# A two-layer convolution kernel: preparation by channel quarters in a ring of five, shifted copies by transfer in that stage

### What does this kernel compute?

```python
# layer 0: a dynamic depthwise 7x7 convolution, its filters made from the image itself
g = group_norm(x, G=32)                                    # x: 16 x 512 x 64 x 64, float32
key = softmax(K_w @ g + K_b, over pixels)                  # 49 taps
filters = einsum('bcn,bnk->bck', g, key)                   # 512 channels x 49
filters = conv0_w @ filters + conv0_b                      # 1x1
filters = relu(layer_norm(filters) * ln_w + ln_b)
filters = conv1_w @ filters + conv1_b                      # 1x1
x = x + depthwise_conv_7x7(g, filters)
# layer 1: spectral mixing
f = fft2(group_norm(x))
x = x + real(ifft2(concat(einsum(f[:, :64], w1), 0, einsum(f[:, -64:], w2))))
```

### Which lines change?

The image is laid out by channel quarters (`quartered_images`): slot `q` of an image holds all pixels of 128 channels. The five slots of `xt` are a ring, `(4 b + q) % 5`, so the first quarter of the next image lies there while the last four of the present one are in use. Statistics, group mean, variance, scale and logits go quarter by quarter; the logits add up over the quarters. The transposed softmax is written back to `z`, and the gather runs after it, one quarter at a time with 128 columns instead of 512. A slot of the ring is loaded again when the gather of its quarter is done. In the preparation, and for the four steps after it, the four copies of `xs` are brought by four transfers (one per shift); from there on ScalarE and VectorE make them, as before. The rims are added after the copies, on all 128 partitions. The tables put 18 convolution steps into the preparation and 18 into the forward stretch.

```diff
-PERIOD, SPAN = 16, 26
+PERIOD, SPAN, LAST_SOONER = 16, 38, 7
 START = [PERIOD * _b for _b in range(IMGS)]
 READY = [_s + SPAN for _s in START]
-CONV_AT = (1, 11, 12, 13, 14, 15)
-LAST_CONV_AT = (16, 18, 20, 21, 23, 24, 25)
+READY[-1] -= LAST_SOONER
+CONV_AT = (7, 11, 13, 14)
+LAST_CONV_AT = (17, 23, 24, 25, 26, 27, 28, 29, 30, 31)
...
-PE_AT = {0: ["mean"], 1: ["var"], 2: ["logits0"], 3: ["logits1"], 4: ["logits2"], 5: ["logits3", "rims", "logit_bias"],
-         7: ["peer_max", "eturn0", "eturn1"], 8: ["gather0", "eturn2"], 9: ["gather1", "eturn3"], 10: ["gather2"],
-         11: ["gather3", "total"], 12: ["taps"], 13: ["conv0"], 17: ["ln_mean"], 19: ["ln_var"], 22: ["conv1"],
-         25: ["bias_fold"]}
+PE_AT = {2: ["mean0"], 4: ["var0"], 7: ["mean1"], 8: ["var1", "logits0"], 9: ["mean2"], 10: ["logits1"], 11: ["var2"],
+         12: ["mean3", "logits2"], 13: ["var3"], 15: ["logits3", "logit_bias", "rims"], 17: ["peer_max"],
+         18: ["eturn0", "eturn1", "eturn2", "eturn3", "total"], 19: ["gather0"], 20: ["gather1"], 21: ["gather2"],
+         22: ["gather3"], 23: ["taps"], 24: ["conv0"], 26: ["ln_mean"], 28: ["ln_var"], 32: ["conv1"], 39: ["bias_fold"]}
...
-PLACES = [("var", 0), ("rows", 0, 4), ("rows", 0, 11), ("columns", 0, 1), ("columns", 0, 6), ("pair", 1), ("pair", 1), ("mean", 1),
-          ("var", 1), ("rows", 1, 7), ("columns", 1, 2), ("columns", 1, 7), ("after", 1)]
+PLACES = [("pair", 0), ("pair", 0), ("pair", 0), ("mean", 0), ("var", 0), ("rows", 0, 4), ("rows", 0, 11),
+          ("columns", 0, 1), ("columns", 0, 6), ("pair", 1), ("pair", 1), ("pair", 1), ("mean", 1), ("var", 1), ("rows", 1, 7),
+          ("columns", 1, 2), ("columns", 1, 7), ("after", 1)]
+WIDE = EARLY + XR
...
     def load(self, sp, n):
         if n >= XR:
             sp.wait_ge(self.step_done, n - XR + 1)
-        src = self.x_steps[ORDER[n]].rearrange("p (q w) -> p q w", q=PAIRQ)
-        sp.dma_start(self.xs[0:QP, n % XR], src).then_inc(self.xs_in[n % XR], 16)
+        src = self.x_steps[ORDER[n]]
+        for k in range(COPIES if n < WIDE else 1):
+            dst = self.xs[QP * k:QP * (k + 1), n % XR].rearrange("p q w -> p (q w)")
+            sp.dma_start(dst[:, 0:PAIRQ * ERUN - k], src[:, k:]).then_inc(self.xs_in[n % XR], 16)
...
-            def next_image(b, m):
-
-                act.wait_ge(pe_step["taps"], TURNS * b + CHUNK * (m + 1))
-                if b + 1 < IMGS:
-                    load_x(act, b + 1, 1 + m)
+            def next_image(b, q):
+
+                act.wait_ge(pe_step["taps"], T * b + q + 1)
+                b_in, q_in = divmod(T * b + q + XSLOTS, T)
+                if b_in < IMGS:
+                    load_x(act, b_in, q_in)
...
             def logits(b, q):
...
-                first = b % 2
-                for c in range(CG // 4 * q, CG // 4 * (q + 1)):
+                for c in range(QCG):
                     for a in range(4):
                         part = slice(QTR * a, QTR * (a + 1))
                         for h in range(2):
-                            rhs = x[part, first:first + NCH, :, h, c, :].rearrange("p s i n -> p (s i) n")
-                            ins = mm(z_ps[TK * h:TK * h + TK, a], kws[part, c, :], rhs, start=c == 0, stop=c == CG - 1)
-                if q == 3:
-                    ins.then_inc(pe_step["logits"], 1)
+                            ins = mm(z_ps[TK * h:TK * h + TK, a], kws[part, QCG * q + c, :],
+                                     x[part, slot_of(b, q), c, h].rearrange("p i n -> p (i n)"),
+                                     start=q == 0 and c == 0, stop=q == T - 1 and c == QCG - 1)
+                ins.then_inc(pe_step["logits"], 1)
...
-            def gather(b, r):
-
-                pe.wait_ge(act_eturn, 4 * b + r + 1)
-                for k in range(CHUNK):
-                    pe.wait_ge(s_turn, TURNS * b + CHUNK * r + k + 1)
+            def gather(b, q):
+
+                pe.wait_ge(act_eturn, T * (b + 1))
+                pe.wait_ge(s_turn, TURNS * b + QCG * (q + 1))
+                for k in range(TURNS):
                     for h in range(2):
-                        ins = mm(taps_ps[TK * h:TK * h + TK, :], e_t[:, r % 2, P * k + TK * h:P * k + TK * (h + 1)],
-                                 x[:, visits(b)[r], k, h].rearrange("p c n -> p (c n)"),
-                                 start=r == 0 and k == 0, stop=r == 3 and k == CHUNK - 1)
-                    ins.then_inc(pe_step["taps"], 1)
+                        ins = mm(taps_ps[TK * h:TK * h + TK, P * q:P * (q + 1)], z[:, k, TK * h:TK * (h + 1)],
+                                 x[:, slot_of(b, q), :, h, k, :], start=k == 0, stop=k == TURNS - 1)
+                ins.then_inc(pe_step["taps"], 1)
```

More of the change, by code:

```diff
@@ L62 @@
 BR = 3
+PIECE = 4096
 XR, WR, ST = 4, 4, 3
-RIM_OPS = 3
-EDGE = 2 * KBLK + 2
+RIM_OPS = 2
+SIDES = 4
+EDGE = SIDES * KBLK + 2
 TK = 64
@@ L97, in order_steps @@
     order, slots, group = [], [], None
-    for s in range(READY[-1] + 1):
+    for s in range(READY[-1] + 2):
         free = s - START[-1] in LAST_CONV_AT if s >= START[-1] + PERIOD else s % PERIOD in CONV_AT
@@ L125 @@
[L125 to L130, removed]
@@ L133 @@
+IMAGE_AT = {START[-1] + 11: 0, START[-1] + 20: 1, START[-1] + 30: 2}
 UNITS = HW // P
@@ L198, in __init__ @@
         self.next = {name: 0 for name in ("load", "bands", "rim", "expand", "copy", "shift")}
+        self.next["copy"] = self.next["shift"] = WIDE
     def upto(self, name, last, step):
@@ L476, in prepare, with slot_of, wait_x, load_x @@
         NCONST, NDENSE = 16 * len(loads), 16 * len(dense_loads)
-        def x_loads(b, slot):
-            return b + 1 if slot in range(1, XSLOTS - 1) else b // 2 + 1
-        def load_x(eng, b, slot):
-            first = b % 2
-            eng.dma_start(xt[:, slot], x_pix[b, slot - first]).then_inc(x_in[slot], 16)
-        block = ctx.enter_context(nc.Block())
[L489 to L499, removed]
+        def slot_of(b, q):
+            return (T * b + q) % XSLOTS
+        def wait_x(eng, b, q):
+            eng.wait_ge(x_in[slot_of(b, q)], 16 * ((T * b + q) // XSLOTS + 1))
+        def load_x(eng, b, q):
+            eng.dma_start(xt[:, slot_of(b, q)], x_pix[b, q], max_dma_last_dim=PIECE).then_inc(x_in[slot_of(b, q)], 16)
+        block = ctx.enter_context(nc.Block())
+        def pieces_at(s, table, pieces):
+            found = []
+            for b in range(IMGS):
+                for at, names in sorted(table.items()):
+                    if START[b] + (LAST_AT.get(at, at) if b == IMGS - 1 else at) == s:
+                        found += [(pieces[name], b) for name in names]
+            return found
+        def known_steps(s, since):
+            return next((i for i, k in enumerate(ORDER) if since[STEPS[k][0]] > s), NSTEP) - 1
         @block.sync
@@ L519, in next_bands, with image_in @@
                 conv.upto("bands", min(last, (done + 1) // GSTEPS + BR - 1), lambda g: conv.load_bands(sp, g))
[L521 to L528, removed]
+            def image_in(i):
+                if i // 2:
+                    sp.wait_ge(pe_step["taps"], T * (IMGS - 1) + 1)
+                else:
+                    sp.wait_ge(pe_step["taps"], T * (IMGS - 1))
+                spectral.load_image(sp, conv, i)
             pieces = {"band_out": band_out, "bands_in": bands_in}
-            for i in range(IMGS - 1):
-                pieces[f"spectral{i}"] = lambda b, i=i: in_last(b, i)
             def step(n, work):
@@ L541, in step @@
                 next_bands(done[0])
[L543 to L546, removed]
+            load_x(sp, 0, 0)
+            sp.wait_ge(consts_in, NCONST)
+            for q in range(1, T):
+                load_x(sp, 0, q)
+            load_x(sp, 1, 0)
             sp.wait_ge(bandw_clear, 1)
@@ L676, in step @@
                     conv.evacuate(act, n)
-            def ahead(m):
-                conv.copy(act, m)
-                if m < ACT_SHIFTS:
-                    conv.shift_by_act(act, m)
-            act.wait_ge(x_in[NCH - 1], 16)
-            for dst, src in dense_loads:
-                act.dma_start(dst[:], src).then_inc(dense_in, 16)
-            schedule(step, pieces, ACT_AT, ("copy", COPY_AHEAD, ahead))
         @block.vector
@@ L763, in means_by_tile @@
                 settle()
-                for o in range(JW):
-                    v.tensor_copy(mean_sel[:, :, o], mean.rearrange("p (t c) -> p t c", c=PCH).unsqueeze(3).broadcast_to(
-                        [P, TPAIRS, PCH, EROWS])).then_inc(s_mean_sel, 1)
-                done(v.scalar_tensor_tensor(shifts[:, b % 2], mean, -1.0, scale, ALU.mult, ALU.mult))
-                done(v.tensor_tensor(c1r[:, b % 2], c1b[:], scale, ALU.mult))
+                for t in range(TPAIRS):
+                    pair = mean[:, PCH * t:PCH * (t + 1)]
+                    v.tensor_copy(mean_sel[:, t], pair.unsqueeze(1).unsqueeze(3).broadcast_to([P, COPIES * JW, PCH, EROWS])
+                                  ).then_inc(s_mean_sel, 1)
```

(59 more changed lines are left out.)

324 lines of the change are left out of this document (161 added, 163 removed).

### What did one profiled run look like?

How to read it: one execution, slowest core, us unless ns; L and a number is a source line. 1 busy time by engine, 2 the same in 40 slices (tenths; PEclk the granted TensorE clock), 3 DMA queues, 4 the chain that set the end, 5 groups by cost and what they waited for, 6 DMA issues and landing times. The chain is left out here.

```text
span 910.7 us, 21076 instructions; the slowest of 8 cores (887.9 to 910.7 us)
## 1 busy us (share of the span) xinstructions
PE 602.2 (66%) x9250; PEld 373.3 (41%) x9250; DVE 394.4 (43%) x756; ACT 329.5 (36%) x425; POOL 257.1 (28%) x430
## 2 busy tenths in 40 slices
PE   0188499459985996774284683567755677567645
PEld 0043454234643372452163462434433444345535
DVE  3748858434853271461421613233322324342217
ACT  0101104684246124763275472134433433334100
POOL 4000002640222023773543634133153314440000
PEclk9998588668675766665598695777877878979778
DMA  9844606941393528634649557999999989988658
GB/s 282 267 112 154 217 1 139 297 132 28 62 297 94 97 43 243 204 116 94 111 141 233 140 174 219 297 262 306 303 298 304 285 270 319 317 276 300 263 121 278
DMA packets 86484, 184.37 MB, mean 202 GB/s; under 512 B 48568, under 2 KB 66744, under 8 KB 77048
## 3 DMA queue, kind: packets, MB, share of 16 engines
q1 hardware_dynamic: 77032, 83.32, 34.6%
q10 hardware_dynamic: 9360, 99.70, 33.6%
HBM read 152.32 MB, written 30.68 MB: 201 GB/s over the span
## 5 line engine op out<-in xcount | busy, mean ns | idle before, releaser
L328 PE MATMUL conv_ps<-xs,ws 128*32 128x256 f32 x2048 | 174.7, 496 | 43.5 <-DMA ident<-in_ident 12.6
L285 ACT COPY xs<-xs 32x2512 f32<-32x2512 f32 x64 | 146.4, 2287 | 71.7 <-POOL xs L261 62.8
L304 DVE COPY xs<-xs 64x2504 f32<-64x2504 f32 x50 | 80.3, 1608 | 208.8 <-ACT xs L285 208.7
L328 PEld LDWEIGHTS conv_ps<-xs,ws 128*32 128x32 f32 x2048 | 75.3, 137 | 130.2 <-issue 74.7
L1460 PE MATMUL m_ps<-xt,xr 128*32 128x64 f32 x4224 | 80.2, 235 | 46.6 <-issue 44.3
L276 POOL TENSOR_TENSOR ws<-bands,ch_mask 128x256 f32<-128x256 f32 x128 | 86.9, 695 | 71.0 <-DMA bands<-band 71.0
L1460 PEld LDWEIGHTS m_ps<-xt,xr 128*32 128x32 f32 x4224 | 72.8, 120 | 59.3 <-issue 57.0
L706 DVE BATCH_NORM_STATS2 stats<-xt 128x6 f32<-128x256 f32 x256 | 84.8, 410 | 24.2 <-DMA xt<-in_x_pix 24.2
L253 POOL COPY xs<-rim 32x144 f32<-32x144 f32 x64 | 26.1, 408 | 239.6 <-DMA xs<-in_x_steps 239.4
L794 DVE STREAM_TRANSPOSE xt<-xt 128x1024 f32<-128x1024 f32 x64 | 73.0, 1206 | 0.0
L923 PE MATMUL z_ps<-xt,kws 32*64 32x512 f32 x1024 | 67.2, 679 | 4.3 <-DVE kws L748 4.3
(11 more groups left out here) (132 smaller groups left out, 675.2 us busy)
## 6 DMA issues: line engine op xcount, KB each, us to landing
xt<-in_wts ACTq DMA_DIRECT2D x31, 2048.0 KB, 12.3
xt<-in_x_pix ACTq DMA_DIRECT2D x11, 2048.0 KB, 14.2
xs<-in_x_steps SPq DMA_DIRECT2D x64, 315.0 KB, 6.2
y_rest<-stage SPq DMA_DIRECT2D x48, 256.0 KB, 5.7
xt<-in_x_pix SPq DMA_DIRECT2D x5, 2048.0 KB, 18.2
bands<-band SPq DMA_DIRECT2D x16, 512.0 KB, 14.0
spec<-xh SPq DMA_DIRECT2D x2, 2112.0 KB, 11.1
y_blk<-stage SPq DMA_DIRECT2D x16, 256.0 KB, 3.3
```

The lines of the kernel that those rows point to most:

```text
L285: self.nc.scalar.copy(self.xs[QP:2 * QP, n % XR, :, 0:ERUN - 1], self.xs[0:QP, n % XR, :, 1:ERUN]).then_inc(self.copied, 1)
L304: self.nc.vector.tensor_copy(self.xs[2 * QP:4 * QP, n % XR, :, 0:ERUN - 2], self.xs[0:2 * QP, n % XR, :, 2:ERUN]).then_inc(self.shifted, 1)
L328: ins = self.nc.tensor.matmul(self.ps[n % 2][QP * q:QP * (q + 1), part], lhs, rhs, start=s == 0, stop=s == 1)
```

### What were the times without the change?

| what | before |
|---|---|
| device time, median of 3 | 924.34 us (910.14 to 925.56) |
| the profiled execution's own time | 912.6 us |
| its span, slowest core | 910.7 us |
| spans of the 8 cores | 887.9 to 910.7 us |
| PE busy | 602.2 us (66%) |
| DVE busy | 394.4 us (43%) |
| ACT busy | 329.5 us (36%) |
| POOL busy | 257.1 us (28%) |
| DMA packets moved | 184.37 MB, mean 202 GB/s |

### What was predicted before the run?

TensorE's waits for whole images were taken to bound the preparation. Gains of 70 us, less charges of 8 (small chains), 10, 5 and 2 us, gave about 45 us off a profiled 912.6 us: 868 us, range 836 to 906 us.

### Faster or slower?

The kernel now needs 4.7% more time.

The changed kernel is slower. Its median is 951.08 us (948.02 to 952.5, 4 runs) against 917.24 us for the kernel before on the same chip; the ratio is 1.0467, with a 95% interval of 1.0407 to 1.0527. TensorE is busy 589.1 instead of 602.2 us, VectorE 380.4 instead of 394.4 and ScalarE 250.2 instead of 329.5 us; only GpSimd has more, 274.7 instead of 257.1 us. So what was added is mostly waiting.

The account below looks back on a forecast made before the run.

Parts of the forecast that it names:

- The first image sooner, 12 us: Preparation: with work by quarters, the first image's logits should end some 12 us sooner.
- Three periods lose the idle time of their load half, 30 us: Image periods: each of three loses most of TensorE's 13 us idle while the next image loads, a further 30 us.
- Six steps out of the preparation, 20 us: Preparation: six of 24 convolution steps leave it, at 3.64 us each, some 20 us gained.
- copies off the path, 8 us: Tail of the preparation: ScalarE's copy and the shift leave each step's path, perhaps 8 us gained.
- Transfers, a charge of 10 us: Preparation: wide steps' extra transfers, 71 us of transfer time, mostly fit beside other work; 10 us charged.
- The sum of 71 us of transfer time: Preparation: three more 315 KB pieces per wide step, 22 steps, 20.8 MB at 294 GB/s, take 71 us.
- Five steps to the forward stretch, 5 us: Forward stretch: five added steps mostly hide in TensorE's 22.84 us wait before the first spectral mean; 5 us remain.
- one to the mix, 2 us: Mix: one more convolution step there costs 2 us.
- The other side: Preparation: wide loads ahead of image quarters, 71 us paid against 50 gained, about 940 us; slower by over 2%: 0.08.

### Why was the prediction wrong?

**What the time came to.** The prediction was 868 us, 45 us faster. The kernel takes 951.08 us, 4.7% slower than before. The forecast put the gain into the image periods (12 and 30 us) and into a shorter tail (20 and 8 us), and charged, among other things, 5 us for steps moved to the forward stretch. The image periods gained 4.9 us in all. The tail is the main cause of the slower time: from the last softmax exchange to the last bias product of the preparation it takes 111.0 instead of 84.7 us, 26.3 us more where less was forecast. And the start of the forward stretch costs 14.6 us.

Three costs show. First, GpSimd adds the rims (the border values of a step's input) four steps ahead, and in front of the weight expansion, which lies two ahead; so each step waits for the transfer of a later step. With the rims two steps ahead, all else equal, the kernel took 927.55 us (2.8 points of the 4.7% given back); the tail went from 111.0 to 93.9 us and the image periods ended 9.6 us sooner. Second, each step's input comes by four transfers instead of one, at the end of a stage where the issue of the last transfers is the chain. With the rims two ahead and one transfer from the thirteenth step on, the kernel took 914.47 us, 1.25% slower than before (0 to 2.5%), and from the last bias product to the beginning of the forward stretch it was 10.2 instead of 28.8 us. In the changed kernel itself that end is not longer than in the kernel before (25.2 against 26.3 us); the four transfers keep it from being short. Third, three convolution steps stand in front of the first statistics of the forward stretch, which start 14.9 us after its beginning instead of at once; this is read from the trace and the order in the code, and no run tested it.

With the first two mended, the mean span of the cores is 897.5 us, against 897.4 us before and 935.1 us changed. That does not mean that the tail is as before. The last exchange comes 21.6 us sooner than in the kernel before, and the way from it to the first spectral mean takes 137.3 us instead of 116.7; of these 20.6 us, 19.2 lie between the beginning of the forward stretch and the mean, the third cost.

**The first image sooner, 12 us.** The first softmax exchange came at 65.4 instead of 67.7 us (mean of the cores), 2.3 us. The first logits did start sooner, at 37.92 instead of 43.46 us, but quarters 2 to 4 are now issued only when the small constants have landed (SyncE waits 15.0 us for them), and the logits of the fourth quarter start at 57.55 us. This term was mis-sized: 2.3 us for 12.

**Three periods lose the idle time of their load half, 30 us.** This step failed. From the first to the last exchange the kernel before takes 254.5 us and the changed one 251.9 us. The term was 30 us and the measured gain 2.6. The statistics and logits do run by quarters, but TensorE's order puts other things in between that wait: a copy of the bias on VectorE (24.2 us in two periods), behind statistics of a quarter still in transfer, and the first convolution step of all (13.1 us), whose bands (the filters, written out by a small store and loaded back) land late. Moving that copy forward did not make the kernel faster (917.11 us for 914.47 without the move); in the first period it uncovered the wait for the bands. These were late because their stores are issued within 0.4 us of a 2 MB quarter and let their wait go after 23.9 to 32.6 us, not 5 to 9. With the quarters held back until then, the last exchange came 10.5 us sooner and the kernel took 941.61 us instead of 951.08. The store is of small pieces: in the window from 142 to 152 us the kernel before moves 4128 packets under 512 bytes for 0.52 MB. The Trainium skill, DMA: Bandwidth & Descriptors (Queues, rings and completion order), says that each DMA engine goes round between the queue rows at packet granularity, and that SP and ACT have a row each; the trace agrees in so far as a store of many small packets on SyncE's row takes about four times as long beside large ones on ScalarE's. What each turn costs, no run here shows.

**Six steps out of the preparation, 20 us, and copies off the path, 8 us.** This step failed too, and by more. The tail has ten steps after the last exchange where it had twelve, and takes 26.3 us more than before instead of less, since each step waits behind the rims of a later one. Mending that gave 17.1 of the 26.3 us back; what holds the other 9.2 us is not shown. That the engines' copies leave is worth something, but not in the tail: with the rims two ahead and one transfer for every step the last exchange came 23.9 us later than with four, and TensorE's wait for VectorE's scales grew from 4.6 to 17.8 us. The gain is in the image periods, where VectorE is full (173.48 us busy of 260), and in the tail, where it is nearly idle (3.61 us of 65), the same change only adds transfers.

**Transfers, a charge of 10 us.** The sum of 71 us of transfer time was no guide. What counted was where they stand: at the end of the stage SyncE takes 36 us to issue its last stores and loads in the kernel with four transfers and the rims two ahead, 16 us with one transfer. Taking four transfers off the last steps alone shortened the way from the last exchange to the spectral mean by 12.6 us.

**Five steps to the forward stretch, 5 us, and one to the mix, 2 us.** The first of these was mis-sized. Three of the five steps stand in front of the first spectral mean and, with the shifted copy that VectorE makes for a later step, delay it by 14.6 us. Behind the mean the forward stretch takes 118.3 instead of 116.4 us. That is 16.5 us against the 5 us charged. All behind it takes 343.0 instead of 342.1 us, so the 2 us for the mix were enough.

**The other side.** The forecast had a slower case at 940 us, by wide transfers in front of the image quarters. Its own terms, 71 us of transfer time against a gain of 50, come to about 934 us. The time was near that, the mechanism was another: with one transfer per step the images are not faster but 23.9 us slower. That the number was near is luck. That GpSimd's order would tie each step to a later step's transfer was not in the prediction at all. It stands in the changed kernel's code, four ahead for the rims and two for the expansion, and not in the cuts of the diff shown above. Nor did mending that order shorten the way from the last bias product to the spectral mean, as one might expect; it grew from 45.5 to 56.0 us. SyncE's issue then ended the preparation (28.8 us instead of 25.2), and the first spectral mean came 27.2 instead of 20.3 us after that.

### What carries over to other kernels?

When two kinds of preparation run on one in-order engine at different look-ahead, the nearer one inherits the farther one's wait: count for each piece which buffer must be free before the piece in front of it can run. A transfer that replaces an engine's copy pays where that engine is full, and costs where the issuing queue is the chain; decide it by stretch, not for the whole stage. Look at what is issued within a microsecond of a small store that somebody waits for. When work is moved across a stage boundary, see on each in-order engine what it then stands in front of: three steps placed ahead of a stage's first statistics cost 14.6 us here.

### What did the runs show of the hardware?

- A store of 2 x 256 KB in pieces of under 512 bytes let its wait go 5.4 to 8.6 us after its issue where a 2 MB load on the other queue followed 3.5 us or more behind, and, in the changed kernel, 23.9 to 32.6 us after it where the load followed 0.4 us behind. At 1.8 to 2.6 us it was 5.9 to 7.6 us in that kernel. In between it is not one value: in the mended kernels a load 1.3 us behind gave 14.7 us, and loads 1.5 us behind 7.2 and 9.9 us. And with one transfer per step, where the issue of the two stores took 2.6 and 3.0 us, a load 3.1 us behind their start gave 18.2 and 25.9 us.
- Issuing can itself be slow: two band stores took 1.34 us of SyncE's queue in one place (239.53 us, in the kernel with the bias copy placed forward) and 20.20 us in another (339.77 us, changed kernel), behind loads of an image in small pieces and three 2 MB loads on the other queue. With the image load placed earlier the issue took 11.2 us (mean of the cores, 21.0 in the changed kernel) and the kernel was no faster; with the image load left in place and the 2 MB loads held back it took 2.4 to 4.9 us.
- TensorE idles for tens of microseconds at the end of the stage, and the clock then stands at 0.50 of full speed, the lower of its two levels (431 to 464 us, changed kernel). After it, the 32 matmul instructions of one step take 3.64 us, and 1.94 us once the clock is back (1.94 us at 503.83 us). The Trainium skill, TensorE: Matmul & The Clock Gate (Part 1: The HAM clock gate), names the two levels of 1.2 and 2.4 GHz; by the 3.64 and 1.94 us the trace agrees.
